# Graph layer: ten of sixteen tiles looked up by products instead of eight, with masks, picks and copies rearranged

## Chip, core and metric

The kernel runs on one core of one Trainium2 chip. The metric is the device time of one execution in microseconds (us). The engines are TensorE (PE; its weight loads are PEld), VectorE (DVE), ScalarE (ACT), GpSimd (POOL) and SyncE (SP); "ACTq" and "SPq" in a row are the queues on which ACT and SP issue DMAs.

## What is computed

A pre-norm graph network of two layers over 6250 nodes of width 512 and 100000 edges sorted by destination. The stage that this case is about needs, for each edge, the source's and the destination's attention terms of 8 heads:

```python
h = jax.nn.leaky_relu(feat @ W.T + b, negative_slope=NEG_SLOPE).reshape(N, NUM_HEADS, OUT_DIM)
e_src = jnp.sum(h * w_att_src, axis=-1)
e_dst = jnp.sum(h * w_att_dst, axis=-1)
e = jax.nn.leaky_relu(e_src[src] + e_dst[dst], negative_slope=NEG_SLOPE)
m = jax.ops.segment_max(e, dst, num_segments=N)
ex = jnp.exp(e - m[dst])
s = jax.ops.segment_sum(ex, dst, num_segments=N)
a = ex / s[dst] * dist
out = jax.ops.segment_sum(h[src] * a[:, :, None], dst, num_segments=N)
```

A second layer then takes means of neighbours' rows and two 512x512 products, and normalises. The inputs are x, src, dst and the edge attributes `dist`.

## The kernel before

The program has four parts in time: the projection of the 49 node tiles (128 nodes each), then the **edge-term stage** (`e_src[src]` and `e_dst[dst]`), then the softmax over the edges of each destination by scans, and then two walks over 392 pairs of edge tiles that gather rows of the node table and sum them by destination.

Edges lie in 784 tiles of 128, worked in 49 **groups** of 16 tiles (`TPC` = 49, `CHUNKS` = 16). In each group:

- **Source terms, fetched.** For `FETCHED` = 8 of the 16 tiles POOL issues one indirect DMA each (line 637, `es_r<-es_tab,st_i`). SP moves a finished group into place (`move`, line 543) and loads the indices of the group after next (`hand`, line 539). Two buffers alternate.
- **Source terms, picked.** For the other `PICKED` = 8 tiles PE makes them by products. A node number is split into a low part (below 256, two halves `q`) and a block number (`BLOCKS` = 25). DVE compares broadcast rows of low parts (`vrow`) and of block numbers (`rrow`) with node numbers and gets one-hot masks `ohv` (two, line 1457) and `ohr` (25 rows, line 1458). PE adds for each tile one product with `only` (25 rows, 200 columns; line 1004), which puts -1e38 wherever the block is another, and six products with the three bf16 parts of the node table (line 1007). DVE takes the maximum over the 25 blocks of two tiles at once (line 1474). The results of two tiles fill one PSUM bank: `PIECES` = 4 banks.
- **Destination terms.** DVE compares the broadcast row `drow` of 2048 destinations with the first node tile `lo` of the group (`ohd`, line 1450), PE makes 16 small products (line 993). Where a group crosses into further node tiles, up to `hi`, DVE makes one more mask per crossing (`ohx`, one buffer, line 1454) and PE 16 more products (`extra`). There are 48 crossings over the 49 groups; the late groups have up to two each, the early ones none or one. DVE then reduces the group's terms (line 1469).
- **Rows.** ACT issues three broadcast loads per group (`rows`, lines 705, 707 and 709: `drow`, `vrow`, `rrow`) into the buffer of the group's parity `k`, and for that waits on `q_e`, which counts the groups whose masks are made.

DVE's order is one after another: `hots(i)` makes all masks of group i, the crossings included, and then `collect(i - 1)` reduces group i - 1. PE's order is destination terms of group i, then its picks. In groups 2 to 5 DVE also makes a quarter each of `same` (lines 1432 and 1434) between masks and reductions.

Ahead of the stage PE transposes the edge attributes in 16 pieces (line 972, two banks in turn) and DVE copies them to `coef` (line 1371). Behind it the softmax begins with 13 pieces of four groups: DVE adds source and destination terms (line 1515), applies the leaky slope (line 1518) and runs a forward scan (line 1506); then come scans over the whole row (line 1533). The sum of a piece waits for the move of its groups' fetched terms (`es_mv`).

Of the kernel before, what the change touches and what calls it, by code (L numbers as in the profile page):

```python
# [52 lines left out]
PICKED = 8  # L53
# [19 lines left out]
def gnn_kernel(nc, x, src, dst, dist, w0t, b0, att_src, att_dst, wst, wnt, bias, gamma, beta, out):  # L73
# [17 lines left out]
    with ctx:  # L91
        def sb(name, shape, dt=F32):
            return ctx.enter_context(nc.sbuf_tensor(name, shape, dt))
# [39 lines left out]
        only = sb("only", [32, SPREAD], BF16)  # L133
# [55 lines left out]
        def cells(buf, first, n, dt):  # L189
            return buf[:, first:first + n // 2].bitcast(dt)  # L190
# [10 lines left out]
        ohx = cells(ex_buf, 2 * GROUP, GROUP, BF16)  # L201
        vrow = [cells(ex_buf, 5 * GROUP // 2 + k * PICKED * P // 2, PICKED * P, BF16) for k in range(2)]
        rrow = [cells(scan, CHUNK // 2 + k * PICKED * P // 2, PICKED * P, BF16)[0:BLOCKS, :] for k in range(2)]
        ohr = [cells(scan, CHUNK // 2 + (2 + k) * PICKED * P // 2, PICKED * P, BF16)[0:BLOCKS, :] for k in range(2)]
# [115 lines left out]
        def nodes_of(eng, i):  # L320

            lo, hi = (eng.value_load(tile_row[0:1, bass.ds(2 * i + q, 1)], min_val=0, max_val=NT - 1) for q in (0, 2))
            return eng.snap(lo), eng.snap(hi)

# [64 lines left out]
        def from_tile(d, first):  # L389

            return not isinstance(d, int) or d >= first
# [186 lines left out]
        def _(pool):  # L578
# [13 lines left out]
            only_f = md[0][0:BLOCKS, 0:SPREAD]  # L592
# [6 lines left out]
            pool.tensor_copy(only[0:BLOCKS, :], only_f).then_inc(late_pad, 1)  # L599
# [76 lines left out]
        def _(act):  # L676
# [37 lines left out]
            groups(act, rows, 2)  # L714
# [189 lines left out]
        def _(pe):  # L904
# [93 lines left out]
            def pick(i, k, n):  # L998
                if not isinstance(i, int) or i >= 1:
                    pe.wait_ge(v_e, (PIECES + 1) * (i - 1) + n + 2)  # L1000
                for t in range(2):
                    o = ps[n][:, t * SPREAD:(t + 1) * SPREAD]
                    edges = slice((2 * n + t) * P, (2 * n + t + 1) * P)
                    mm(o, ohr[k][:, edges], only[0:BLOCKS, :], start=True, stop=False, skip_group_check=True)
                    for q in range(2):
                        for m in range(3):
                            last = mm(o, ohv[k][q][:, edges], es3[:, (3 * q + m) * SPREAD:(3 * q + m + 1) * SPREAD],  # L1007
                                      start=False, stop=(q == 1 and m == 2), skip_group_check=True)
                last.then_inc(p_e, 1)

            def edge_terms(i, k):
                lo, hi = nodes_of(pe, i)
                pe.wait_ge(q_d, i + 1)
                if not isinstance(i, int) or i >= 2:
                    pe.wait_ge(v_e, (PIECES + 1) * (i - 2) + 1)
                own_terms(i, k, ohd[k], lo, True).then_inc(p_d, 1)

                def extra(d):
                    pe.wait_ge(q_x, d)
                    own_terms(i, k, ohx, d, False).then_inc(p_x, 1)  # L1020
                rest_of(pe, lo, hi, extra)
                pe.wait_ge(q_e, i + 1)
                for n in range(PIECES):
                    pick(i, k, n)

# [157 lines left out]
        def _(dve):  # L1183
# [182 lines left out]
            n = 4  # L1366
            for b in range(8):
                for q in range(2):
                    dve.wait_ge(e_tr, n + 1)
                    o = coef[:, 0:TILES * HEADS].rearrange("p (a b h) -> p b h a", b=8, h=HEADS)[:, b, 4 * q:4 * q + 4, :]  # L1370
                    copy(o, ps[4 + n % 2][:, 0:4 * ROWS].rearrange("p (h a) -> p h a", h=4)).then_inc(e_ev, 1)
                    n += 1


# [72 lines left out]
            def hots(i, k):  # L1447
                lo, hi = nodes_of(dve, i)
                dve.wait_ge(row_in[k], 24 * (i - k) + 48)
                ts(ohd[k], drow[k], node_f[:, bass.ds(lo, 1)], None, ALU.is_equal).then_inc(q_d, 1)  # L1450

                def extra(d):
                    dve.wait_ge(p_x, d)
                    ts(ohx, drow[k], node_f[:, bass.ds(d, 1)], None, ALU.is_equal).then_inc(q_x, 1)
                rest_of(dve, lo, hi, extra)
                for q in range(2):
                    ts(ohv[k][q], vrow[k], node_f[:, q:q + 1], None, ALU.is_equal)
                ts(ohr[k], rrow[k], node_f[0:BLOCKS, 0:1], None, ALU.is_equal).then_inc(q_e, 1)

            def collect(i, k):  # L1460

                last = NT - 1
                if isinstance(i, int) and i == TPC - 1:
                    dve.wait_ge(p_x, NT)
                else:
                    hi = dve.value_load(tile_row[0:1, bass.ds(2 * i + 2, 1)], min_val=0, max_val=last)
                    dve.wait_ge(p_x, dve.snap(hi) + 1)
                dve.wait_ge(p_d, i + 1)
                dve.tensor_reduce(ed_e[:, bass.ds(i * P, P)].rearrange("p (t h) -> p t h", h=HEADS),
                                  ps[6 + k][:, 0:3 * P].rearrange("p (t m h) -> p t h m", m=3, h=HEADS), AX.X,  # L1470
                                  ALU.add).then_inc(v_e, 1)
                for n in range(PIECES):
                    dve.wait_ge(p_e, PIECES * i + n + 1)
                    dve.tensor_reduce(
                        es_all[:, bass.ds(i * P + n * 2 * HEADS, 2 * HEADS)],
                        ps[n][:, 0:2 * SPREAD].rearrange("p (t r) -> p t r", r=BLOCKS), AX.X,
                        ALU.max).then_inc(v_e, 1)

            def step(i, k):
# [3 lines left out]
                if not isinstance(i, int) or i >= 1:  # L1483
                    collect(i - 1, 1 - k)
# [5 lines left out]
            collect(TPC - 1, 0)  # L1490
# [257 lines left out]
```

## Time and profile before

| | us |
|---|---|
| median of 3 runs | 3310.05 (3306.38 to 3316.54) |
| the profiled execution | 3318.13, of which the trace's span is 3316.3 |
| POOL's fetches of the edge-term stage | 273.8 to 810.2 |
| PE's products of that stage | 297.9 to 737 |
| first row of the scan over the whole row of edges | 816.74 |

The page gives busy time by engine over the whole program. Since the engines' parts differ by stage, the edge-term stage is read from the trace between 260 and 820 us. In a timeline row the first number is the start in us from the span's beginning, the second the busy time in us, and a bracket tells how long the engine sat idle before and what ended that.

### The profile page before, as it was taken

What the parts mean: (1) busy time and instruction counts of PE and PEld (TensorE: products, weight loads), DVE (VectorE), ACT (ScalarE), POOL (GpSimd) and SP (SyncE); (2) the same over time, 40 slices, a digit from 0 to 9 for tenths busy, and PEclk for the clock granted to TensorE, in tenths of its full rate; (3) what the DMA queues carried; (4) which work ended last, traced back from release to release, by engine and by line L of the source; (5) the groups of instructions that cost most, each with busy time, mean ns of one, the idle gap of its engine ahead of it and who ended that gap; (6) DMA issues with size and microseconds to landing.
All of it is one profiled execution on the core that took longest, in us unless ns stands there. A gap on an engine that the chain in (4) does not pass through costs nothing.

```text
span 3316.3 us, 69830 instructions
## 1 busy us (share of the span) xinstructions
PE 2734.7 (82%) x11615; PEld 1538.8 (46%) x11616; DVE 2160.7 (65%) x4390; ACT 1319.3 (40%) x3738; POOL 2308.8 (70%) x2074
## 2 busy tenths in 40 slices
PE   6887999871499999999999966677788888888997
PEld 2434776550255555555555433334444444444443
DVE  7786665454766666666666765556667777666665
ACT  2330000001345555555666653334444454444443
POOL 3556777775477777777777648887878877766561
PEclk9997998775699999999999985557788999989898
DMA  4553443320367777777777766566666677656552
GB/s 116 136 148 91 118 120 95 77 47 6 111 197 203 214 216 221 229 230 233 239 240 231 228 217 172 170 172 180 187 203 200 201 213 218 201 177 191 165 176 90
DMA packets 237136, 570.23 MB, mean 172 GB/s; under 512 B 69163, under 2 KB 69164, under 8 KB 236970
## 3 DMA queue, kind: packets, MB, share of 16 engines
q0 software_dynamic: 137984, 412.77, 44.4%
q10 hardware_dynamic: 65538, 132.16, 12.1%
q1 hardware_dynamic: 33576, 24.88, 2.7%
q8 instruction: 12, 0.20, 0.0%
q14 instruction: 26, 0.21, 0.0%
HBM read 515.71 MB, written 52.54 MB: 171 GB/s over the span
## 4 chain that ended last, share of the span: by engine, by line
PE 40%; issue 19%; POOL 13%; DVE 11%; DMA 9%; DVEq 3%; ACT 2%; ACTq 1%; POOLq 0%; SPq 0%
PE bank L1095 11%; PE bank L1059 11%; POOL es_r L637 9%; PE bank L1130 7%; DMA g_ring<-h_tab,idx_ring 6%; PE bank L1139 5%; POOL g_ring L656 4%; PE bank L1128 2%; PE bank L958 2%; DVE st L1204 1%; PE bank L1061 1%; DMA xt<-x 1%; DVE lo_r L1676 1%; DVE ohr_rest L1445 1%; DVE hn L1628 1%
## 5 line engine op out<-in xcount | busy, mean ns | idle before, releaser
L656 POOL DMA_INDIRECT g_ring<-h_tab,idx_ring x1568 | 1771.7, 1130 | 672.2 <-issue 406.1
L1059 PE MATMUL bank<-msg,oh_rest 128*128 x1560 | 855.2, 637 | 69.8 <-DVE oh_rest L1445 53.8
L828 ACT ACTIVATE hi_r<-g_ring (+1 forms) x392 | 414.3, 1058 | 624.7 <-PE bank L1095 325.9
L1676 DVE TENSOR_TENSOR lo_r<-g_ring,hi_r (+1 forms) x392 | 480.2, 1225 | 199.4 <-ACT hi_r L828 180.6
L1095 PE MATMUL bank<-hi_r,ohr_rest 128*128 x780 | 424.5, 544 | 188.2 <-DVE ohr_rest L1445 187.9
L751 ACT ACTIVATE msg<-g_ring,coef (+1 forms) x1572 | 418.2, 336 | 284.4 <-SPq L562 164.8
L637 POOL DMA_INDIRECT es_r<-es_tab,st_i x392 | 408.1, 1041 | 131.1 <-issue 128.1
L1061 PEld LDWEIGHTS bank<-ex_buf,oh_rest 128*128 128x128 f32 x1560 | 296.4, 190 | 373.2 <-issue 373.2
L1599 DVE TENSOR_TENSOR msg<-g_ring,coef (+1 forms) x393 | 377.6, 961 | 134.6 <-SPq L562 84.9
L1445 DVE TENSOR_SCALAR oh_rest<-iod,dst_e 128x128 f32<-128x128 f32 x780 | 237.9, 314 | 213.1 <-PE bank L1061 180.6
L1445 DVE TENSOR_SCALAR ohr_rest<-iod,dst_e 128x128 fp32r<-128x128 f32 x780 | 213.6, 296 | 238.5 <-PE bank L1095 216.3
L1095 PE MATMUL bank<-lo_r,ohr_rest 128*128 x780 | 352.1, 451 | 0.0
L1095 PEld LDWEIGHTS bank<-hi_r,ohr_rest 128*128 128x128 f32 x780 | 169.5, 217 | 367.0 <-issue 345.4
L1007 PE MATMUL bank<-es,g_ring 128*128 128x200 bf16 x2352 | 302.0, 271 | 0.0
L1059 PEld LDWEIGHTS bank<-msg,oh_rest 128*128 128x128 f32 x1560 | 235.1, 190 | 85.9 <-issue 85.1
L1130 PE MATMUL bank<-scan,hT 128*128 128x512 f32 x392 | 230.7, 743 | 0.0
L1061 PE MATMUL bank<-ex_buf,oh_rest 128*128 x1560 | 222.6, 215 | 0.0
L723 ACT COPY ex_buf<-edf 128x512 f32<-128x512 f32 (+1 forms) x13 | 8.2, 633 | 535.8 <-DVE edf L1518 535.8
L1007 PEld LDWEIGHTS bank<-es,g_ring 128*128 128x128 bf16 x2352 | 197.7, 104 | 47.5 <-issue 11.8
L728 ACT COPY idx_ring<-src_e (+1 forms) x800 | 145.6, 184 | 137.9 <-DVE scan L1533 49.1
L1095 PEld LDWEIGHTS bank<-lo_r,ohr_rest 128*128 128x128 f32 x780 | 174.6, 224 | 43.9 <-issue 22.5
L958 PE MATMUL bank<-g_ring,hT 128*128 128x512 f32 x392 | 183.7, 614 | 0.0
(187 smaller groups left out, 2820.1 us busy)
## 6 DMA issues: line engine op xcount, KB each, us to landing
ex_buf<-node_tab ACTq DMA_DIRECT2D x49, 512.0 KB
g_ring<-h_tab,idx_ring POOLq DMA_INDIRECT x1568, 3.8
xt<-x ACTq DMA_DIRECT2D x94, 256.0 KB, 3.7
h_tab<-ho SPq DMA_DIRECT2D x49, 256.0 KB, 2.9
ex_buf<-low_rows ACTq DMA_DIRECT2D x49, 256.0 KB
x_tab<-hn ACTq DMA_DIRECT2D x49, 256.0 KB, 4.2
h_tab<-ho ACTq DMA_DIRECT2D x49, 256.0 KB
ho<-h_tab ACTq DMA_DIRECT2D x49, 256.0 KB, 4.2
```

The costliest lines, as they stand in the source:

```text
L637: pool.indirect_dma_start(es_r[k][:, c * HEADS:(c + 1) * HEADS], None, es_tab, bass.IndirectOffsetOnAxis(ap=st_i[k][:, c:c + 1], axis=0)). ...
L656: pool.indirect_dma_start(g_ring[:, k * GW + t * DIM:k * GW + (t + 1) * DIM], None, table, bass.IndirectOffsetOnAxis(ap=idx_ring[:, 2 * m ...
L751: last = act.activation(msg[:, bass.ds((u % WEIGHED) * GW + col, HEAD_DIM)], g_ring[:, bass.ds((u % RING) * GW + col, HEAD_DIM)], ACT.Copy ...
L828: act.activation(ring(hi_r, u, WORK, GW), ring(g_ring, u, RING, GW), ACT.Copy).then_inc(hi1, 1)
L1007: last = mm(o, ohv[k][q][:, edges], es3[:, (3 * q + m) * SPREAD:(3 * q + m + 1) * SPREAD], start=False, stop=(q == 1 and m == 2), skip_gro ...
L1059: mm(ps[k][:, :], one_hot[:, :], msg[:, bass.ds((u % WEIGHED) * GW + t * DIM, DIM)], start=start, stop=True, skip_group_check=True)
L1061: return mm(ps[2 + k][:, 0:EW], one_hot[:, :], ex_buf[:, bass.ds((2 * u + t) * EW, EW)], start=start, stop=True, skip_group_check=True)
L1095: last = mm(ps[k][:, :], one_hot[:, :], part[:, bass.ds((u % WORK) * GW + t * DIM, DIM)], start=start and part is hi_r, stop=True, skip_gr ...
L1130: last = mm(ps[6 + k][:, :], hT[k][:, c * P:(c + 1) * P], ws[:, c * DIM:(c + 1) * DIM], start=False, stop=False)
L1445: return ts(o, iod[k][:, :], dst_e[:, bass.ds(2 * u + t, 1)], None, ALU.is_equal)
L1599: tt(msg[:, bass.ds((u % WEIGHED) * GW, heads * HEAD_DIM)].rearrange("p (a e) -> p a e", e=HEAD_DIM), g_ring[:, bass.ds((u % RING) * GW, h ...
L1676: tt(ring(lo_r, u, WORK, GW), ring(g_ring, u, RING, GW), ring(hi_r, u, WORK, GW).bitcast(F32), ALU.subtract).then_inc(lo1, 1)
```

## The change

`PICKED` goes from 8 to 10, so that POOL fetches six tiles per group and PE picks ten, in five banks. The block masks `rrow`, `ohr` and `only` have 128 rows in place of 25. PE's order within a group becomes picks first, destination terms behind them. The crossing masks have two buffers, and DVE makes them after `collect(i - 1)`. `collect` reduces the picks first and the destination terms last. ACT waits, before it loads the rows of group i, for the end of `collect(i - 2)` (`v_e`) and no longer for the masks of group i - 2. The 16 copies of the edge attributes move from DVE to ACT.

```diff
-PICKED = 8
+PICKED = 10
...
-        only = sb("only", [32, SPREAD], BF16)
+        only = sb("only", [P, SPREAD], BF16)
...
-        ohx = cells(ex_buf, 2 * GROUP, GROUP, BF16)
+        ohx = [cells(ex_buf, 2 * GROUP + PICKED * P, GROUP, BF16), cells(g_ring, past + 2 * PICKED * P, GROUP, BF16)]
...
+        def extras_of(eng, lo, hi, body):
...
+            with eng.If(lo < hi):
+                body(second, 0, second)
+                eng.nop()
+            with eng.If(lo + 1 < hi):
+                body(third, 1, second)
+                eng.nop()
...
             def rows(i, k):
 
                 if not isinstance(i, int) or i >= 2:
-                    act.wait_ge(q_e, i - 1)
+                    act.wait_ge(v_e, (PIECES + 1) * (i - 1))
...
                 act.dma_start(rrow[k], block_rows[bass.ds(i, 1), 0:PICKED * P]
-                              .to_broadcast([BLOCKS, PICKED * P])).then_inc(row_in[k], 16)
+                              .to_broadcast([P, PICKED * P])).then_inc(row_in[k], 16)
...
-            groups(act, rows, 2)
+            rows(0, 0)
+            rows(1, 1)
+            n = 4
+            for b in range(8):
+                for q in range(2):
+                    act.wait_ge(e_tr, n + 1)
...
+                    act.copy(o, ps[4 + n % 2][:, 0:4 * ROWS].rearrange("p (h a) -> p h a", h=4)).then_inc(e_ev, 1)
+                    n += 1
...
             def edge_terms(i, k):
                 lo, hi = nodes_of(pe, i)
-                pe.wait_ge(q_d, i + 1)
-                if not isinstance(i, int) or i >= 2:
-                    pe.wait_ge(v_e, (PIECES + 1) * (i - 2) + 1)
-                own_terms(i, k, ohd[k], lo, True).then_inc(p_d, 1)
-
-                def extra(d):
-                    pe.wait_ge(q_x, d)
-                    own_terms(i, k, ohx, d, False).then_inc(p_x, 1)
-                rest_of(pe, lo, hi, extra)
                 pe.wait_ge(q_e, i + 1)
                 for n in range(PIECES):
                     pick(i, k, n)
+                pe.wait_ge(q_d, i + 1)
+                if from_tile(i, 2):
+                    pe.wait_ge(v_e, (PIECES + 1) * (i - 1))
+                own_terms(i, k, ohd[k], lo, True).then_inc(p_d, 1)
...
             def step(i, k):
-                hots(i, k)
+                lo, hi = nodes_of(dve, i)
+                hots(i, k, lo)
                 if isinstance(i, int) and 2 <= i < 6:
                     same_part(i - 2)
-                if not isinstance(i, int) or i >= 1:
-                    collect(i - 1, 1 - k)
+                if from_tile(i, 1):
+                    collect(i - 1, 1 - k, lo)
+                extras(k, lo, hi)
```

ACT's queue in the kernel before, behind the loads of groups 0 and 1 (`node_tab` fills `drow`, `low_rows` fills `vrow`, `block_rows` fills `rrow`); the wait is on the masks' count `q_e`:

```order
L329 UNCONDITIONAL_BRANCH
L329 ISA
L705 ISA [waits q_e]
L705 DMA ex_buf<-node_tab 128x2048
L707 DMA ex_buf<-low_rows 128x1024
L709 DMA scan<-block_rows 25x1024
```

The same place in the changed kernel:

```order
L738 COPY coef<-bank 128x4x98 [waits e_tr] x16
L740 UNCONDITIONAL_BRANCH
L740 ISA
L722 ISA [waits v_e]
L722 DMA ex_buf<-node_tab 128x2048
L724 DMA ex_buf<-low_rows 128x1280
L726 DMA scan<-block_rows 128x1280
```

The attribute copies now stand ahead of the loop, the loads wait on DVE's reductions (`v_e`), and the two pick loads are longer.

DVE in the loop of the kernel before, from the load of `lo` and `hi` to the first crossing mask of a group:

```order
L322 ISA
L322 TENSOR_LOAD tile_row
L322 ISA x3
L322 TENSOR_LOAD tile_row
L322 ISA x2
L1450 ISA [waits row_in1]
L1450 TENSOR_SCALAR ex_buf<-ex_buf,node_f 128x2048
L336 COMPARE_AND_BRANCH
L337 ISA
L337 UNCONDITIONAL_BRANCH
L1454 ISA [waits p_x]
L1454 TENSOR_SCALAR ex_buf<-ex_buf,node_f 128x2048
```

DVE in the loop of the changed kernel, from the end of `collect` through the two crossing masks:

```order
L1491 REGISTER_ALU [waits p_d]
L1492 ISA [waits p_x]
L1492 TENSOR_REDUCE edf<-bank 128x128
L329 COMPARE_AND_BRANCH
L1479 ISA [waits p_x]
L1479 TENSOR_SCALAR ex_buf<-ex_buf,node_f 128x2048
L329 UNCONDITIONAL_BRANCH
L332 COMPARE_AND_BRANCH
L1479 ISA [waits p_x]
L1479 TENSOR_SCALAR g_ring<-ex_buf,node_f 128x2048
```

The crossing masks moved from the head of a group's masks to behind the last reduction of the group before, into two buffers; the loads of the next `lo` and `hi` and the next `hots`, which waits on `row_in`, follow them.

## Rows read from the trace of the kernel before

**Rows 1.** The page: span, and busy time of each engine

```profile
span 3316.3 us, 69830 instructions
PE 2734.7 (82%) x11615; PEld 1538.8 (46%) x11616; DVE 2160.7 (65%) x4390; ACT 1319.3 (40%) x3738; POOL 2308.8 (70%) x2074
```

**Rows 2.** The fetches' line: min/median/max ns, first and last start in us

```profile
L637 POOL DMA_INDIRECT es_r<-es_tab,st_i x392: 941/947/3178, 273.8 to 809.2; - x196
```

**Rows 3.** Timeline around the last terms and the softmax's first pieces

```profile
736.69 0.57 DVE L1474 TENSOR_REDUCE edf<-bank 128x16 f32<-128x400 f32 x1 [1.04 <-PE bank L1007]
...
738.53 0.67 DVE L1515 TENSOR_TENSOR edf<-edf 128x512 f32<-128x512 f32 x1
...
764.07 0.69 DVE L1515 TENSOR_TENSOR edf<-edf 128x512 f32<-128x512 f32 x1
...
814.18 0.29 DVE L1515 TENSOR_TENSOR edf<-edf 128x128 f32<-128x128 f32 x1 [7.38 <-issue]
...
816.74 13.22 DVE L1533 TENSOR_TENSOR_SCAN edf<-same,edf 128x6272 f32<-128x6272 bf16 x1
```

**Rows 4.** Waits from 300 to 740 us: total, times, longest

```profile
DVE ex_buf L1454 <- PE bank L993: 77.7, 12, 8.7
```

**Rows 5.** Timeline of PE and DVE in one group, clock full

```profile
483.29 1.02 PE L993 MATMUL bank<-ed,ex_buf 128*128 x32
...
484.25 0.26 PE L1004 MATMUL bank<-only,scan 25*128 25x200 bf16 x1
484.44 0.69 PE L1007 MATMUL bank<-es,g_ring 128*128 128x200 bf16 x6
485.06 0.25 PE L1004 MATMUL bank<-only,scan 25*128 25x200 bf16 x1
...
485.66 0.75 DVE L1450 TENSOR_SCALAR ex_buf<-ex_buf,node_f 128x2048 bf16<-128x2048 int16 x1 [1.48 <-issue]
...
486.33 0.75 DVE L1454 TENSOR_SCALAR ex_buf<-ex_buf,node_f 128x2048 bf16<-128x2048 int16 x1
...
486.99 0.88 DVE L1457 TENSOR_SCALAR g_ring<-ex_buf,node_f 128x1024 bf16<-128x1024 bf16 x2
...
487.79 0.47 DVE L1458 TENSOR_SCALAR scan<-scan,node_f 25x1024 bf16<-25x1024 bf16 x1
...
488.19 0.54 DVE L1469 TENSOR_REDUCE edf<-bank 128x384 f32 x1
...
488.65 1.51 DVE L1474 TENSOR_REDUCE edf<-bank 128x400 f32 x3
```

**Rows 6.** Timeline of PE at half clock, two tiles one after the other

```profile
612.42 0.34 PE L1004 MATMUL bank<-only,scan 25*128 25x200 bf16 x1 [1.44 <-DVE edf L1474]
...
613.81 0.34 PE L1004 MATMUL bank<-only,scan 25*128 25x200 bf16 x1
```

**Rows 7.** Timeline: last mask of a group, first load that it releases

```profile
524.55 0.47 DVE L1458 TENSOR_SCALAR scan<-scan,node_f 25x1024 bf16<-25x1024 bf16 x1
...
525.19 0.34 ACTq L705 DMA_DIRECT2D ex_buf<-node_tab  x1
```

**Rows 8.** Stretches of two groups' loads: busy times, PEclk, DMA share, GB/s

```profile
526.00:529.80 3.80, 3.64 (x55) 2.67 (x55) 2.07 (x4) 0.00 (x0) 2.88 (x4) 1.00 0.87 233
...
612.50:616.10 3.60, 3.60 (x19) 2.26 (x20) 3.60 (x8) 0.00 (x0) 3.09 (x2) 0.50 0.86 235
```

**Rows 9.** Loads of 256 KB into xt, 100 to 260 us

```profile
DMA to landing us min/median/max: 2.5/2.8/3.3
```

**Rows 10.** Timeline ahead of the stage: transposes, copies, first mask

```profile
266.83 1.03 PE L972 MATMUL bank<-ident,edf 98*128 98x98 f32 x8
...
271.65 1.46 DVE L1371 COPY coef<-bank 128x392 f32<-128x392 f32 x2
...
297.00 0.75 DVE L1450 TENSOR_SCALAR ex_buf<-ex_buf,node_f 128x2048 bf16<-128x2048 int16 x1 [1.55 <-issue]
```

**Rows 11.** Groups by line, 300 to 740 us: busy, mean ns, idle before

```profile
L1432 DVE TENSOR_TENSOR same<-scan 128x1568 bf16<-128x1568 int16 (+1 forms) x4 | 3.8, 961 | 0.0
```

More of the change, by code:

```diff
@@ L200, in gnn_kernel @@
                      for q, dt in ((0, I16), (1, BF16)))
-        ohx = cells(ex_buf, 2 * GROUP, GROUP, BF16)
-        vrow = [cells(ex_buf, 5 * GROUP // 2 + k * PICKED * P // 2, PICKED * P, BF16) for k in range(2)]
-        rrow = [cells(scan, CHUNK // 2 + k * PICKED * P // 2, PICKED * P, BF16)[0:BLOCKS, :] for k in range(2)]
-        ohr = [cells(scan, CHUNK // 2 + (2 + k) * PICKED * P // 2, PICKED * P, BF16)[0:BLOCKS, :] for k in range(2)]
+        vrow = [cells(ex_buf, 2 * GROUP + k * PICKED * P // 2, PICKED * P, BF16) for k in range(2)]
+        rrow = [cells(scan, CHUNK // 2 + k * PICKED * P // 2, PICKED * P, BF16) for k in range(2)]
+        ohr = [cells(scan, CHUNK // 2 + (2 + k) * PICKED * P // 2, PICKED * P, BF16) for k in range(2)]
         past = 2 * CHUNK - 2 * WORK * GW - 4 * DIM
@@ L323, in nodes_of @@
             return eng.snap(lo), eng.snap(hi)
+        def extras_of(eng, lo, hi, body):
+            second = nc.s_assert_within(lo + 1, 1, NT - 1, skip_runtime_bounds_check_because="lo < hi")
+            third = nc.s_assert_within(lo + 2, 2, NT - 1, skip_runtime_bounds_check_because="lo + 1 < hi")
+            with eng.If(lo < hi):
[4 more added lines that the diff above has]
+                eng.nop()
+            with eng.If(lo + 2 < hi):
+                with eng.Fori(lo + 3, hi + 1) as d:
+                    body(d, 1, d)
+                eng.nop()
+            eng.nop()
         def groups(eng, body, peeled):
@@ L598, in _ @@
             pool.wait_ge(late_pad, 3)
-            pool.tensor_copy(only[0:BLOCKS, :], only_f).then_inc(late_pad, 1)
+            pool.tensor_copy(only[:, :], only_f).then_inc(late_pad, 1)
             pool.wait_ge(late_pad, 4)
@@ L1003, in pick @@
                     edges = slice((2 * n + t) * P, (2 * n + t + 1) * P)
-                    mm(o, ohr[k][:, edges], only[0:BLOCKS, :], start=True, stop=False, skip_group_check=True)
+                    mm(o, ohr[k][:, edges], only[:, :], start=True, stop=False, skip_group_check=True)
                     for q in range(2):
@@ L1363, in _ @@
             head_sums(NT - 1, 0, NT // 2)
[L1366 to L1372, printed above, removed]
             dve.wait_ge(b_mm, 1)
@@ L1445, in one_hot, with hots, extras, extra @@
                 return ts(o, iod[k][:, :], dst_e[:, bass.ds(2 * u + t, 1)], None, ALU.is_equal)
-            def hots(i, k):
-                lo, hi = nodes_of(dve, i)
+            def hots(i, k, lo):
                 dve.wait_ge(row_in[k], 24 * (i - k) + 48)
[L1450 to L1455, printed above, removed]
                 for q in range(2):
                     ts(ohv[k][q], vrow[k], node_f[:, q:q + 1], None, ALU.is_equal)
[L1458 to L1471, printed above, removed]
+                ts(ohr[k], rrow[k], node_f[:, 0:1], None, ALU.is_equal).then_inc(q_e, 1)
+                ts(ohd[k], drow[k], node_f[:, bass.ds(lo, 1)], None, ALU.is_equal).then_inc(q_d, 1)
+            def extras(k, lo, hi):
+                def extra(d, q, before):
+                    dve.wait_ge(p_x, before)
+                    ts(ohx[q], drow[k], node_f[:, bass.ds(d, 1)], None, ALU.is_equal).then_inc(q_x, 1)
+                extras_of(dve, lo, hi, extra)
+            def collect(i, k, hi):
                 for n in range(PIECES):
@@ L1477, in collect @@
                         ALU.max).then_inc(v_e, 1)
+                dve.wait_ge(p_d, i + 1)
+                dve.wait_ge(p_x, hi + 1)
+                dve.tensor_reduce(ed_e[:, bass.ds(i * P, P)].rearrange("p (t h) -> p t h", h=HEADS),
+                                  ps[6 + k][:, 0:3 * P].rearrange("p (t m h) -> p t h m", m=3, h=HEADS), AX.X,
+                                  ALU.add).then_inc(v_e, 1)
             def step(i, k):
[L1480 removed]
+                lo, hi = nodes_of(dve, i)
+                hots(i, k, lo)
                 if isinstance(i, int) and 2 <= i < 6:
                     same_part(i - 2)
[L1483 to L1484 removed]
+                if from_tile(i, 1):
+                    collect(i - 1, 1 - k, lo)
+                extras(k, lo, hi)
             dve.wait_ge(b_code, 1)
@@ L1489, in _ @@
             groups(dve, step, 6)
-            collect(TPC - 1, 0)
+            collect(TPC - 1, 0, NT - 1)
             dve.memset(ex3[:, :, HEADS:EW], 1.0)
```

14 lines of the change are left out of this document (12 added, 2 removed).

## The prediction

> **What bounds the kernel now.** I read the page first [rows 1]: no engine is busy all the time, so the shares over the whole program decide nothing, and the change touches one stage only. I then read that stage. The fetches of POOL run without a real pause from 273.8 to 809.2, 392 in number, 1.369 us from start to start, against a median of 0.947 us busy [rows 2]. PE and DVE are done with all products and reductions at 737.26 (the last reduction starts at 736.69 and takes 0.57) [rows 3]. Behind it the softmax's pieces run on DVE 2.55 us apart (the first sum at 738.53, the eleventh at 764.07), and then stop: the thirteenth, which needs the last fetch, is at 814.18, 5 us behind the last fetch's start, and the scan over the whole row begins at 816.74 [rows 3]. So POOL sets the end of this stage, and PE with DVE have about 45 us to spare: without waiting for POOL the thirteenth sum would stand at 738.53 + 12 x 2.55 = 769.1. What follows 816.74 is not touched by the change, so the question is only what becomes of 816.74. A difference within 0.3% (10 us) is about what a measurement of this kernel can't tell from none.
>
> **What it takes from POOL.** Six fetches in place of eight per group: 49 x 6 = 294. At 1.369 us they end at 273.8 + 402 = 676. If what goes beyond 1.25 us each is a stall per group and not per fetch, at about 687. Either way POOL has over 120 us less to do, and the thirteenth sum could stand near 691. That is the gain, and it counts only if PE and DVE are done 31 us (12 pieces) ahead of it, at 660. They had until 778 before.
>
> **What it does to PE.** The tile period at full clock is 0.81 us (484.25 to 485.06), and the six products of 128 rows need 0.088 us each ((0.69 - 0.25) / 5), but the first stands 0.19 us behind the product with 25 rows [rows 5]. Seven products at the even pace would be 0.62 us. I take the steps at the 25-row product as gone, so ten tiles are 6.2 us where eight were 6.5. If the steps stay, ten are 8.1 us. The Trainium skill, "TensorE: Matmul & The Clock Gate", section "LDWEIGHTS (loading the stationary operand)", says that a weight load is timed by its columns and not by its rows; by that alone 128 rows would buy nothing and the 8.1 us would hold. Destination terms cost 0.48 us per mask (32 products in 0.96, 483.29 to 484.25) [rows 5]. A group with two crossings is then 6.2 + 3 x 0.48 = 7.6 us at full clock. At half clock a tile took 1.39 us before [rows 6]; with even products I expect 1.2, so a group of two crossings takes about 13.8 us.
>
> **What it does to DVE.** From the spacings in [rows 5]: a mask of 1024 costs 0.40 us, one of 2048 costs 0.67, so one of 1280 costs 0.47. The masks of a group are 3 x 0.47 + 0.67 = 2.08 us. Five pick reductions at 0.48 (three in 1.51 with their tail) and one of destination terms at 0.46 are with the tail 2.95 us. Crossing masks are 0.67 each. The waits of DVE for PE at crossings, 77.7 us in 12 waits [rows 4], go: a crossing mask is now made once PE is done with the group before. That would be a good exchange if nothing else were late.
>
> **What is late next: the rows.** Before, the loads for group i were released by the masks of group i - 2 [rows 7] and needed at the masks of group i, a whole group later, and I see no wait for them in the trace. Now they are released by the end of `collect(i - 2)`. But DVE's very next work behind `collect(i - 2)` is the crossing masks of group i - 1 (0 to 1.3 us) and then `hots(i)`, which needs these loads. There is no work in between that could hide them. DVE is in order, so `collect(i - 1)`, the crossings of group i and all later reductions are queued behind this wait, and PE has only the products of group i - 1 to do (masks made, 7.6 us) before it waits too. The changed code makes the whole stage a chain: loads, masks, reductions, loads.
>
> The length of the load: ACT issues 0.17 us behind the release (525.02 to 525.19), the traffic starts 0.81 us later (526.00) [rows 7, 8], and three loads of 512, 256 and 50 KB kept the queues busy for 3.8 us at 233 GB/s, other traffic included; another group's, with PE at half clock, 3.6 us at 235 [rows 8]. A load of 256 KB lands 2.8 us behind its issue in the stage before [rows 9]. The new loads are 512, 320 and 320 KB (`rrow` goes to 128 rows of 1280), 1180 in place of 838 thousand bytes. From the 256 KB load: 2.8 + (1180 - 262) / 233 = 6.7 us, and with ACT's 0.17 some 6.8 us from the end of `collect` to the first mask. Its bounds: 4.8 us if the added bytes and the completion cost nothing (0.17 + 4.61, the time to 529.80), and 8.0 us if the rate falls to 190 GB/s.
>
> **The period.** 6.8 + 2.08 + 2.95 = 11.8 us per group. Against it, what PE needs: it can begin group i + 1 when `collect(i)` has reduced the first piece, 0.6 us behind the masks of group i + 1, and must be done when the last reduction is due, 11.8 + 2.5 = 14.3 us behind them. It has 13.7 us and needs 7.6 at full clock and 13.8 at half. Since PE idles 4 us per period at full clock, and in the kernel before the clock stood at half in stretches around such waits [rows 6], I expect a good part of the stage at half clock. But it costs next to nothing, because PE is not what the chain waits for.
>
> **The start.** PE's first transposes of attributes are done at 267.9 while DVE comes to copy them only at 271.65 [rows 10], since it ends the projection first. ACT is free by then. I take 5 us off the start of the masks: 292 in place of 297.00 [rows 10] (bounds: 0, and 6). Group 0 is done at about 305, its products mostly at half clock.
>
> **The sum.** Last but one `collect`: 305 + 47 x 11.8 + 6 (DVE's parts of `same` in four groups, 0.96 for the compare [rows 11] and some 0.6 for the rest) = 866. The last group has no loads ahead of it but PE's products behind the masks: 9 us, between 7 at full clock and 13 at half. So 875. From there the pieces run unhindered, since POOL has long been done: 1.27 + 12 x 2.55 + 2.56 (814.18 to 816.74) = 34.4 us [rows 3]. The scan begins at 909 in place of 816.74: **+93 us**. The profiled execution took 3318.13 us, so 3411 there; it lay 8 us above the median of 3310.05, so on the median 3403.
>
> **Rivals.** (1) The loads are shorter than I think. The break-even is a period of (816.74 - 34.4 - 9 - 6 - 305) / 47 = 9.8 us, which is a load of 4.8 us, my lower bound. For it speaks that peaks within a load are faster than its mean, against it that both loads of [rows 8] have the same mean. The time would lie between 3310 and 3360. The Trainium skill, "DMA: Bandwidth & Descriptors", section "Bandwidth", gives 341 GB/s for a load of 1 MB; by that figure the traffic would be an estimated 3.5 us, the period about 10.3 and the time about 3332, and the 233 to 235 GB/s of the rows speak against it.
>
> (2) The load is hidden after all, and PE or DVE is the bound. This is the other side: faster. Its place is the first mask of each group; it decides if the rows land before DVE is through with the crossing masks, within 1.3 us of the release, or if the release comes earlier than I read it. Then a group costs PE 6.2 + 2 x 0.48 on average (one crossing) = 7.2 us and DVE 2.08 + 2.95 + 0.67 and the load of `lo` and `hi`, about 6.8: the last `collect` at 305 + 48 x 7.3 = 655, the scan near 693 with POOL ending at the same time, so -123 us: 3187. With the steps of the 25-row product still there it is 9.1 us per group, the scan at 776, -41 us: 3269. Both sizes speak for what the change could be worth, and nothing in the order of DVE's instructions speaks for it.
>
> (3) PE at half clock becomes the bound, and the loads are at their upper end. With 1.39 us per tile as in [rows 6] a group of two crossings is 15.7 us. About 14.6 us on average would add 130 us to mine: 3535. Against it: such a PE would never idle, and in the kernel before it came back to full clock while it worked without a pause. A load of 8.0 us alone gives a period of 13.0 and 3460.
>
> **Chances.** The chain of loads, masks and reductions with a load of 5.8 to 7.6 us, 3355 to 3440: 0.70. Rival 1: 0.13, a third of it within 10 us of no change. Rival 2: 0.07. Rival 3 and slow loads: 0.10. The range of 3320 to 3450 leaves out rival 2, the larger part of rival 3, and the lowest part of rival 1. Faster by over 0.3%: 0.07. Within: 0.04. Slower: 0.89.
>
> **What would show it.** In the changed profile each group's first mask on DVE should wait about 5.5 to 6.8 us for `row_in`, shown as a wait for a DMA or as "issue"; the loads' issues should stand 0.2 us behind the destination reduction; the period from one group's first mask to the next should be 11.8 us; POOL should end near 680; the wait at crossing masks should be gone, and PE should show gaps of several us before the first pick. The tile period at full clock should be 0.62 us (0.81 if the steps stay). Ahead of the stage ACT should copy from about 268. The pieces should run 2.55 us apart to the end. I am wrong if the period is below 9.8 us, most of all if first masks do not wait for their rows.

## The result, and the profile after

| | us |
|---|---|
| before, median of 4 runs | 3308.22 (3298.32 to 3316.54) |
| after, median of 4 runs | 3401.36 (3396.35 to 3406.44) |
| after over before | 1.0283, 95% interval 1.0252 to 1.0314 |
| predicted | 3403 (3320 to 3450), slower with 0.89 |
| profiled execution after | 3397.76, of which the span is 3395.8 |

The span grew by 79.5 us and the median by 93: the profiled execution of the kernel before lay 10 us above its median, that of the kernel after 4 us below. The scan over the whole row begins 85.0 us later (901.74 in place of 816.74 in [rows 3]), and what follows it took 5.5 us less. This rest was between 2484 and 2509 us long in the runs of this study, with no order that follows the changes in the stage, so 5.5 is within its scatter. Of the 85 us, 4.6 lie ahead of the stage: the projection ended later in this execution (the first transpose of attributes stands at 271.45 and not at 266.83). In e14, the same kernel once more, it stands at 266.75. So some 80 us are what the change did.

The page of the kernel after, its first lines, answers to [rows 1]:

```profile
span 3395.8 us, 71125 instructions
PE 2747.9 (81%) x12301; PEld 1659.3 (49%) x12302; DVE 2182.7 (64%) x4423; ACT 1330.9 (39%) x3754; POOL 2198.2 (65%) x1976
```

POOL lost 110 us of work, and the kernel is slower: nothing on this line says so. The fetches' line (min/median/max ns, first and last start) answers to [rows 2]:

```profile
L654 POOL DMA_INDIRECT es_r<-es_tab,st_i x294: 940/944/1431, 278.4 to 664.1; - x147
```

The 294 fetches end 145 us sooner than the 392 did. The waits of the kernel after from 290 to 900 us (total, times, longest) tell what took POOL's place; they answer to [rows 4]:

```profile
DVE g_ring L1471 <- DMA scan<-block_rows: 274.8, 47, 6.8
...
PE bank L1033 <- DVE edf L1486: 146.2, 47, 5.1
```

DVE waits 47 times, once in each group but the first two, for the last of the three row loads. The wait at crossing masks, 77.7 us before, is gone from the list. PE waits behind it. One period in the timeline of DVE and of ACT's queue, against [rows 5] and [rows 7]:

```profile
581.92 0.54 DVE L1492 TENSOR_REDUCE edf<-bank 128x384 f32 x1
582.38 0.73 DVE L1479 TENSOR_SCALAR ex_buf<-ex_buf,node_f 128x2048 bf16<-128x2048 int16 x1
589.03 1.02 DVE L1471 TENSOR_SCALAR g_ring<-ex_buf,node_f 128x1280 bf16<-128x1280 bf16 x2 [5.91 <-DMA scan<-block_rows]
589.96 0.76 DVE L1472 TENSOR_SCALAR scan<-scan,node_f 128x1280 bf16<-128x1280 bf16 x1
590.64 0.79 DVE L1473 TENSOR_SCALAR ex_buf<-ex_buf,node_f 128x2048 bf16<-128x2048 int16 x1
591.35 2.48 DVE L1486 TENSOR_REDUCE edf<-bank 128x400 f32 x5
593.76 0.54 DVE L1492 TENSOR_REDUCE edf<-bank 128x384 f32 x1
...
582.63 0.34 ACTq L722 DMA_DIRECT2D ex_buf<-node_tab  x1
```

The reader sees the ring: the destination reduction ends at 582.46, ACT issues the first load 0.17 us later, DVE makes its one crossing mask and then stands for 5.91 us, the masks begin at 589.03, the reductions behind them at 591.35, and the next destination reduction ends at 594.30. The period is 594.30 - 582.46 = 11.84 us: load 6.57, masks 2.32, reductions 2.95.

PE in the same period, full clock:

```profile
584.69 0.25 PE L1033 MATMUL bank<-only,scan 128*128 128x200 bf16 x1
584.78 0.68 PE L1036 MATMUL bank<-es,g_ring 128*128 128x200 bf16 x6
585.29 0.25 PE L1033 MATMUL bank<-only,scan 128*128 128x200 bf16 x1
...
588.30 0.95 PE L1022 MATMUL bank<-ed,ex_buf 128*128 x32
591.97 0.35 PE L1033 MATMUL bank<-only,scan 128*128 128x200 bf16 x1 [2.72 <-DVE edf L1486]
592.11 1.21 PE L1036 MATMUL bank<-es,g_ring 128*128 128x200 bf16 x6
593.11 0.37 PE L1033 MATMUL bank<-only,scan 128*128 128x200 bf16 x1
```

A tile takes 0.60 us at 2.4 GHz (0.81 before [rows 5]) and the product behind the one of `only` starts 0.09 us later, not 0.19. Behind the idle 2.7 us the clock is at its half: 592.11 to 593.28 and on, 1.17 us per tile. The end of the stage answers to [rows 3]:

```profile
866.34 0.56 DVE L1492 TENSOR_REDUCE edf<-bank 128x128 f32<-128x384 f32 x1 [0.28 <-PE bank L1022]
...
868.16 0.67 DVE L1534 TENSOR_TENSOR edf<-edf 128x512 f32<-128x512 f32 x1
...
899.11 0.29 DVE L1534 TENSOR_TENSOR edf<-edf 128x128 f32<-128x128 f32 x1
...
901.74 13.22 DVE L1552 TENSOR_TENSOR_SCAN edf<-same,edf 128x6272 f32<-128x6272 bf16 x1
```

The thirteenth sum no longer waits for a fetch. The softmax's pieces now run one after the other and all lie behind the last reduction.

### The profile page after: what moved, and what is told of

It is laid out like the page before. It is cut to its first block, busy times and chain, and to the rows that moved or that the text cites. A ratio compares the mean times of both kernels' runs of the same rounds, so it can differ in the third digit from the quotient of the medians.

```text
span 3395.8 us, 71125 instructions
## 1 busy us (share of the span) xinstructions
PE 2747.9 (81%) x12301; PEld 1659.3 (49%) x12302; DVE 2182.7 (64%) x4423; ACT 1330.9 (39%) x3754; POOL 2198.2 (65%) x1976
## 4 chain that ended last, share of the span: by engine, by line
PE 42%; issue 15%; DVE 15%; DMA 14%; DVEq 5%; POOL 4%; ACT 2%; ACTq 2%; POOLq 0%; SPq 0%
PE bank L1125 13%; PE bank L1089 10%; DMA scan<-block_rows 7%; PE bank L1160 7%; DMA g_ring<-h_tab,idx_ring 6%; PE bank L1169 5%; POOL g_ring L673 4%; PE bank L987 2%; PE bank L1158 2%; DVE edf L1486 2%; DVE st L1234 1%; DVE ohr_rest L1466 1%; PE bank L1091 1%; DMA xt<-x 1%; DVE lo_r L1695 1%
## 5 line engine op out<-in xcount | busy, mean ns | idle before, releaser
L1036 PE MATMUL bank<-es,g_ring 128*128 128x200 bf16 x2940 | 375.5, 284 | 0.0
L654 POOL DMA_INDIRECT es_r<-es_tab,st_i x294 | 293.4, 998 | 95.9 <-issue 88.8
L1036 PEld LDWEIGHTS bank<-es,g_ring 128*128 128x128 bf16 x2940 | 311.6, 113 | 13.3
L1033 PE MATMUL bank<-only,scan 128*128 128x200 bf16 x490 | 140.2, 286 | 158.9 <-DVE edf L1486 146.2
L1471 DVE TENSOR_SCALAR g_ring<-ex_buf,node_f 128x1280 bf16<-128x1280 bf16 x98 | 50.9, 561 | 276.6 <-DMA scan<-block_rows 274.8
```

Source lines behind the costliest of these rows:

```text
L654: pool.indirect_dma_start(es_r[k][:, c * HEADS:(c + 1) * HEADS], None, es_tab, bass.IndirectOffsetOnAxis(ap=st_i[k][:, c:c + 1], axis=0)). ...
```

## The experiments

All ratios are to the kernel before on the same chip, with 95% intervals. "Period" is the mean distance of the destination reductions from group 0 to group 48, 48 groups. The runs come from three comparisons (e1 to e4, e7 to e10, e11 to e14), in which the kernel before took 3302.52, 3303.22 and 3295.54 us; the kernel after took 3401 in its own and 3381 beside e11 to e13. A plain difference of times from different comparisons can be off by 10 to 20 us, so the start of the scan over the whole row stands beside it.

### e1: the release alone

```diff
-                    act.wait_ge(v_e, (PIECES + 1) * (i - 1))
+                    act.wait_ge(q_e, i)
```

ACT waits only until the masks of group i - 1 are made (which are also made after those of group i - 2), not for reductions and crossing masks.

> The changed kernel with one line altered: the row loads of group i are released by the masks of group i - 1 (its pick masks counted in q_e), which stand behind the crossing masks of group i - 2 on DVE, and no longer by the end of collect(i - 2). Everything else stays. Theory (chain of loads): the reductions (2.95 us) and the last mask (0.67) leave the chain, so a group takes the load (6.57 us from release to first mask in the changed kernel) and the three pick masks (1.6), 8.2 us in place of 11.87. 48 groups give about -160 us: the scan over the whole row near 741 us in place of 901.74, and 3240 in all (3225 to 3260), which is below the kernel before. Rival (PE at half clock or DVE's own work bounds the stage): the period stays above 11 us and the time within 20 us of 3401.

Measured: 3330.55 (3310 to 3346.5), ratio 1.0081 (1.0053 to 1.0110). 71 us of the 93 are gone (67 by the start of the scan, 834.21 for 901.74), so the late release was most of the loss. But the forecast for this run was 90 us too low: the period is 10.3 us, not some 8. Its waits, from 290 to 900 us:

```profile
DVE edf L1486 <- PE bank L1036: 122.5, 183, 2.3
...
PE bank L1033 <- issue: 86.6, 40, 2.5
...
DVE g_ring L1471 <- issue: 51.6, 43, 2.1
```

The row loads do not stand there any more. Now DVE waits for PE, and PE stands 2.2 us in 40 groups for nothing that the profile shows:

```profile
582.26 0.95 PE L1022 MATMUL bank<-ed,ex_buf 128*128 x32
...
585.53 0.26 PE L1033 MATMUL bank<-only,scan 128*128 128x200 bf16 x1 [2.32 <-issue]
```

### e2: the loads in two parts

The loads for the picks (`vrow`, `rrow`) come first, released a group earlier, and `drow` has its own semaphore. To make room for it, `v_go` is merged into `p_go`, for which no engine waits, and `b_tr` into `b_mm`, which is counted ahead of the stage; this holds in e7, e9 and e11 to e13 too.

```diff
-                    act.wait_ge(v_e, (PIECES + 1) * (i - 1))
+                    act.wait_ge(q_e, i - 1)
...
+                    act.wait_ge(q_e, i)
+                act.dma_start(drow[k], node_tab[bass.ds(i * GROUP, GROUP)].rearrange("(a n) -> a n", a=1)
+                              .to_broadcast([P, GROUP])).then_inc(drow_in[k], 16)
```

> The changed kernel with the loads split: low parts and block numbers of group i are released by the pick masks of group i - 2, as in the kernel before, and only the destinations' row by the pick masks of group i - 1; it has semaphores of its own. Theory: both loads are then hidden, since the destinations' row alone should take about 3.5 us and has 5 us or more. The stage is bound by DVE and PE together, 7.4 to 8.0 us per group; the last reduction ends near 690, the scan starts near 722, the whole takes 3220 (3200 to 3240). Rival (the loads matter only as long as reductions stand in the chain): no better than with the release by the masks of group i - 1, 3240 or more.

Measured: 3326.16 (3311 to 3339), ratio 1.0062 (1.0030 to 1.0095), period 10.26: as e1. The forecast missed by over 100 us, for the same reason: with the rows there early, the stand of PE remains (86.4 us in 40 waits) and the loads no longer matter.

### e3: the kernel before with the late release alone

```diff
-                    act.wait_ge(q_e, i - 1)
+                    act.wait_ge(v_e, (PIECES + 1) * (i - 1))
```

> The kernel before with one line altered: the row loads of group i are released by the end of collect(i - 2), as in the changed kernel. Eight picks, 25-row masks and the old order stay. Theory: a load of 838 thousand bytes needs about 5.1 us from release to first mask, then 1.9 to 2.6 of masks and 2.4 of reductions: 9.4 to 10.1 us per group, over 11 in the dozen groups that wait for PE at a second crossing. The last reduction ends near 806 in place of 737, and since POOL's end hides what comes before 782, the scan starts near 840 in place of 816.74: about +24 us, 3334 (3320 to 3350). Rival (the late release alone does no harm; more picks or the new order do): within 5 us of the kernel before.

Measured: 3364.16 (3360 to 3370), ratio 1.0185 (1.0137 to 1.0234), a larger loss than forecast. The wait appears in the kernel before too, with nothing else changed:

```profile
DVE ex_buf L1450 <- DMA scan<-block_rows: 252.0, 47, 5.8
```

The period is 10.99 us ((828.20 - 300.61) / 48) where it was 8.95 ((730.22 - 300.70) / 48), and the scan starts at 868.94. With the old 838 thousand bytes DVE came to its first mask 5.4 us behind the release (577.57 to 582.95), so the 342 thousand added bytes cost about 1.2 us of the 6.57.

### e4: 25 rows in the kernel after

`rrow`, `ohr` and `only` go back to 25 rows, as in the kernel before.

```diff
-                mm(o, ohr[k][:, edges], only[:, :], ...
+                mm(o, ohr[k][:, edges], only[0:BLOCKS, :], ...
```

> The changed kernel with block numbers, their masks and the product with them on 25 rows again; ten picks and the late release stay. Theory: the load shrinks by 264 thousand bytes, 1.1 us at 233 GB/s, while PE's tiles go from 0.60 back to 0.81 us at full clock, for which PE has room: a period of 10.7 us in place of 11.87, about -55 us, 3347 (3330 to 3365). Rival (PE is what the chain waits for): slower than the changed kernel by up to 2 us per group, 3401 to 3500.

Measured: 3470.16 (3460 to 3487), ratio 1.0503 (1.0439 to 1.0566), period 13.07. The rival was right. A tile is 0.81 us at full clock and 1.39 at half. Behind a stand of 2.3 us:

```profile
584.60 0.34 PE L1033 MATMUL bank<-only,scan 25*128 25x200 bf16 x1 [2.33 <-issue]
...
585.99 0.34 PE L1033 MATMUL bank<-only,scan 25*128 25x200 bf16 x1
```

Seven of the ten tiles behind that stand are at half clock. DVE now waits for PE's picks between its reductions, where it waited 5.0 us in all in the kernel after:

```profile
DVE edf L1486 <- PE bank L1036: 105.9, 101, 2.3
```

It still waits 224.9 us for rows, so the slow tiles add to the chain of the loads. PE had little room in the kernel after: the 128 rows are worth 69 us there (68 by the start of the scan, 969.39 for 901.74).

### e7: TensorE's table reads behind its picks

The stand of PE follows `lo, hi = nodes_of(pe, i)`, two reads of a table into registers at the head of each group. In the kernel before, the reads stood behind the 56 pick products of the group before; with the picks first, only the destination products lie ahead of them, here 0.95 us of work. e7 is e2 with the reads moved:

```diff
             def edge_terms(i, k):
-                lo, hi = nodes_of(pe, i)
                 pe.wait_ge(q_e, i + 1)
                 for n in range(PIECES):
                     pick(i, k, n)
+                lo, hi = nodes_of(pe, i)
```

> The kernel of e2 (three row loads in two parts, each released as soon as its buffer has been read) with one thing moved: TensorE reads the two node numbers of a group from the table behind that group's 70 pick products, not at the head of the group. Theory: the 2.3 us in which TensorE stood still between the destination products of one group and the first pick of the next (86 us in e1 and e2) are the two table reads, which only 0.95 us of queued products cover; behind the picks 6 us of products cover them. Then the gap goes, the clock does not fall in it, the period falls from 9.3 to 10.3 us to about 8.3 (ten tiles at 0.60, one destination product group of 0.95, branches and handshakes), and the time is 3225 to 3260, faster than both kernels. Rival: the gap is the branches around the extra nodes or the handshake with VectorE's masks; then it stays and the time is 3326, as e2. Second rival: the gap was cover for VectorE, which takes its place with 122 us of waits turned into work: 3290.

Measured: 3217.23 (3208 to 3225), ratio 0.9717 (0.9680 to 0.9755), **faster than both kernels**. The moved reads alone are worth 109 us over e2 (112 by the start of the scan, 717.77 for 829.74), and more than forecast (3225 to 3260). The same place in the timeline:

```profile
569.34 1.04 PE L1025 MATMUL bank<-ed,ex_buf 128*128 x32
...
570.83 0.26 PE L1036 MATMUL bank<-only,scan 128*128 128x200 bf16 x1 [0.45 <-issue]
```

The period is 7.90 us. The windows from 300 to 680 us, of e7 and below of e2 (length, busy times of PE, PEld, DVE, ACT and POOL, PEclk, DMA share, GB/s):

```profile
300.00:680.00 380.00, 346.16 (x4898) 330.53 (x4896) 292.44 (x537) 0.00 (x0) 278.28 (x275) 1.00 0.50 150
```

```profile
300.00:680.00 380.00, 301.33 (x3629) 288.53 (x3628) 232.35 (x411) 0.00 (x0) 275.53 (x273) 0.87 0.42 120
```

With the stand goes the half clock: 1.00 in place of 0.87. In the same 380 us PE makes 4898 products in place of 3629. The stand and the clock went together, and no run parts their shares of the 109 us. This is the second rival of the prediction (3187, if the load is hidden and PE the bound) come true in another kernel.

### e8: only the reads moved, late release kept

> The kernel after, with only the two table reads of TensorE behind the picks; the row loads are still released by the last sum of the group before. Theory: the load of the rows (6.4 us from issue to landing) ends last in each group, and TensorE's gap lies inside that wait, so nothing is won: 3401, within 0.3% of the kernel after, and VectorE still waits about 275 us for the rows. Rival: the gap is on the path of each group even here (TensorE's destination products come later because of it); then up to 2.3 us times 48 = 110 us go, 3290.

Measured: 3401.09 (3390 to 3405), ratio 1.0287 (1.0249 to 1.0324), the kernel after. The same edit that is worth 109 us in e7 is worth nothing here, since the wait for rows covers it:

```profile
DVE g_ring L1471 <- DMA scan<-block_rows: 274.7, 47, 7.2
```

### e9: VectorE's table reads behind its masks too

> As e7, and VectorE too reads its two node numbers later, behind the three masks for the picks instead of ahead of them (in e2 VectorE stood 1.1 us ahead of each first mask without waiting for anything shown, 57 us in all). Theory: TensorE can start its picks 1 us sooner, period about 7.6 us, 3200 to 3230. Rival: TensorE's ten tiles at 0.60 and the destination products set the period by themselves (7.0 to 8.3 us), and the reads only stand in another place: within 0.3% of e7. Where the clock is at half (1.17 us per tile) a period is over 12 us, and then neither helps.

Measured: 3221.31 (3214 to 3226), ratio 0.9732 (0.9694 to 0.9771): as e7, so the rival. DVE's own stands of 1.1 us before the masks are gone (54.5 us in e7, 1.7 here), and they had cost nothing. That PE sets the pace is borne out by e12: two tiles fewer, at 0.60 us each, take 1.18 us off the period.

### e12 and e13: what the other parts are worth with the path clear

e12 is e7 with `PICKED = 8`:

> e7 with eight tiles of a group picked instead of ten; GpSimd fetches the other eight, as in the kernel before. Theory: GpSimd's fetches bound this stage in the kernel before (they ended at 810, the scan began at 816.74); they end there again, all that VectorE and TensorE gained is hidden, and the time is that of the kernel before, 3290 to 3310. Then the two extra picked tiles are worth 80 us once the row loads and the table reads are off the path. Rival: less work per group on TensorE matters more (six tiles' worth of time less per period): faster than 3217.

Measured: 3300.61 (3285 to 3314), ratio 1.0011 (0.9977 to 1.0045), as forecast. The period is 6.72 us. DVE's last destination reduction is at 627.77, a hundred us sooner than in the kernel before (730.22), and the time is the same, since POOL's last fetch still starts at 800.24 (809.2 before):

```profile
627.77 0.56 DVE L1496 TENSOR_REDUCE edf<-bank 128x128 f32<-128x384 f32 x1 [0.36 <-PE bank L1025]
```

Its last fetch and the scan, in the timeline:

```profile
800.24 0.94 POOL L655 DMA_INDIRECT es_r<-es_tab,st_i  x1 [0.30 <-issue]
807.74 13.22 DVE L1556 TENSOR_TENSOR_SCAN edf<-same,edf 128x6272 f32<-128x6272 bf16 x1
```

So with the loads and the reads off the path, the two extra picked tiles are worth 83 us (3300.61 for 3217.23; 90 by the start of the scan), as long as the 128 rows are there too (e13).

e13 is e7 with 25 rows as in e4:

> e7 with block numbers, their mask and their product on 25 rows, as in the kernel before. In e4 a tile took 0.81 us at full clock against 0.60 with 128 rows. Theory: TensorE sets e7's period of 7.8 us (it is busy some 90% of the stage at full clock), so ten tiles more at 0.21 make 9.9 us a group, 49 x 2.1 = 103 us, 3320. If the clock falls as well (1.39 a tile), 3400 or more. Rival: TensorE has room and the masks and reductions of VectorE set the pace: 3217 to 3230.

Measured: 3290.07 (3280 to 3302), ratio 0.9988 (0.9962 to 1.0015), 30 us below the forecast. The period is 9.49, 1.6 us more than e7's and not 2.1. From the first to the last tile of a group there are nine steps of 0.21 more, 1.85 us; behind the last tile's start the destination products come 0.11 us sooner than in e7 (0.71 for 0.82, mean of 48 groups) and the next group's first pick 0.15 us sooner behind these (1.50 for 1.65). 1.6 x 49 = 78, and the scan starts 80 us later (797.67 against 717.77). The clock stayed at 1.00. So ten picked tiles with 25 rows would only reach the kernel before.

### e10, e11 and e14: ScalarE's copies

e10 is the kernel after with the 16 copies back on DVE, e11 is e7 with the same, e14 the kernel after once more.

> The kernel after, with the 16 attribute copies given back to VectorE. The prediction put 5 us on this part. In the kernel after the first mask came at 296.65 us of the span, with VectorE's copies before at 297.00; ScalarE took 0.82 us for each copy and TensorE's transposes came 1.6 us apart at half clock. Theory now: TensorE's transposes set the pace on either engine, so the time is 3401, within 3 us of the kernel after. Rival (the prediction's step): 5 us slower, 3406.

> The fastest kernel so far (e7, 3217), with the 16 attribute copies back on VectorE. e10 against the kernel after was 14 us shorter, but its first mask came only 1.2 us earlier (295.43 against 296.65) and the scan over the whole row at the same 901.77; the rest of the 10 us of its span lay behind that scan, where nothing of the change works. Theory: the copies are worth 1 to 2 us on either engine, so 3216, within 0.3% of e7. Rival: the copies on ScalarE cost 10 to 14 us somewhere, and here 3205.

> The kernel after as it is, beside e11 to e13 and the kernel before on one chip. It was 3401.36 in its own comparison, and e10 (copies on VectorE) 3386.65 in another, 14.7 apart. Theory: with the copies on ScalarE it stays at 3395 to 3406, so the two kernels differ by about 0.3 to 0.4%. Rival: the difference was between the chips or hours of the two comparisons, and it comes out at 3387.

| | time | ratio | first transpose | first mask | between |
|---|---|---|---|---|---|
| before | 3308.22 | | 266.83 | 297.00 | 30.17 |
| e10, copies on DVE | 3386.65 | 1.0240 (1.0203 to 1.0278) | 265.35 | 295.43 | 30.08 |
| e11, copies on DVE | 3211.29 | 0.9736 (0.9685 to 0.9788) | 264.23 | 294.31 | 30.08 |
| after | 3401.36 | 1.0283 | 271.45 | 296.65 | 25.20 |
| e14, the same | 3381.15 | 1.0262 (1.0205 to 1.0318) | 266.75 | 291.94 | 25.19 |
| e7, copies on ACT | 3217.23 | 0.9717 | 268.25 | 293.46 | 25.21 |

e10 was forecast at 3401, with 3406 as the rival, e11 at 3216, e14 at 3395 to 3406; all three came out lower, e10 and e14 by more than 14 us. My readings of the first masks, that the engine makes no difference (296.65 against 297.00, ahead of e10) or 1 to 2 us (296.65 against 295.43, ahead of e11), were wrong: the projection ahead of them ended at another time in each run. Counted from the first transpose, the copies on ACT save some 4.9 us every time, and the prediction had said 5. The whole times can't show it: the kernel after itself came out at 3401 and at 3381 in two comparisons, and the ratios overlap. In e14 the scan starts at 892.01, 9.7 us sooner than in the kernel after, and 4.7 of them come from the start:

```profile
291.94 1.01 DVE L1471 TENSOR_SCALAR g_ring<-ex_buf,node_f 128x1280 bf16<-128x1280 bf16 x2 [1.44 <-issue]
```

## The prediction, step by step

The time came out 2 us from the forecast; several terms did not, and they partly cancel.

- **POOL**: predicted end 676 to 687; its last fetch started at 664.1. From 278.4 on, 294 fetches took 1.32 us each and not 1.369. It costs nothing, since POOL is far from the path.
- **Tile on PE**: predicted 0.62 us at full clock and 1.2 at half; measured 0.60 and 1.17. The steps at the 25-row product are gone: 0.10 us behind it (0.19 to 0.09) and 0.11 us ahead of it (the way of the six others to the next one, 0.62 to 0.51). e13 against e7 shows 73 us between the two kernels (80 by the start of the scan). The weight load itself is as long with 25 rows as with 128, and with 25 PEld stands still ahead of it; the rows are of e13 and of the kernel after:

```profile
567.28 0.09 PEld L1036 LDWEIGHTS bank<-only,scan 25*128 25x128 bf16 x1 [0.16 <-issue]
585.21 0.10 PEld L1033 LDWEIGHTS bank<-only,scan 128*128 128x128 bf16 x1
```

  The Trainium skill, "TensorE: Matmul & The Clock Gate", section "LDWEIGHTS (loading the stationary operand)", has weight loads timed by columns, not rows. The trace agrees for the load's own time, 0.09 and 0.10 us; what would follow from it alone, that the rows buy nothing, does not hold, since the cost lies in the steps around the load. What makes the steps was not tested.
- **Masks**: predicted 2.08, measured 2.32 in the period shown, and from 2.05 up in the others, with a median of 2.22 over the 47 periods and 2.18 in the mean without `same`. Reductions: 2.95, as said.
- **The load**: predicted 6.8 us from the end of `collect` to the first mask; measured 6.57 at 582, and 6.51 in the mean over the 47 periods (6.10 to 7.17). This is the term that was mis-sized: 0.3 us too long, with masks 0.1 too short. The 47 intervals of the stage took 552.9 us; less 6.0 for `same` they are 11.64 each and not 11.8, 7.7 us in all. In the chain of waits the load is the largest piece:

```profile
583.55 5.46 DMA scan<-block_rows
```

- **The rate of the load**: 218 GB/s while it ran, POOL's fetches included. They are the windows of one load and of the stage (columns as above, the last one GB/s):

```profile
583.40:588.90 5.50, 5.50 (x76) 5.39 (x74) 0.00 (x0) 0.00 (x0) 4.28 (x5) 0.89 0.78 218
300.00:860.00 560.00, 411.93 (x4886) 392.32 (x4884) 282.85 (x539) 0.00 (x0) 276.66 (x278) 0.84 0.38 104
```

  By the figure of the Trainium skill, "DMA: Bandwidth & Descriptors", section "Bandwidth", 341 GB/s for a load of 1 MB, the period would have been an estimated 10.3 us. The trace disagrees for these three broadcast loads: 218 GB/s, and a period of 11.64.

- **The start**: 5 us by the copies on ACT, measured 4.9 (see e14). In this run it was hidden by a projection that ended 4.6 us later, so the masks began at 296.65 and not at 292. Group 0 was done 10.3 us behind them and not 13: at 306.96, where I had 305. That the start came within 2 us of the forecast is luck: with the projection of the kernel before, the scan would have begun near 897, 12 us ahead of the forecast, and in e14 it began at 892.01.
- **The last group**: 9 us predicted, 7.0 measured (859.86 to 866.90); PE was at full clock from 861 on.
- **The tail**: 34.4 predicted, 34.8 measured (866.90 to 901.74), with pieces 2.65 us apart and not 2.55. They are 2.65 apart in the kernel before too; 2.55 was the mean with the first step of 1.4 us in it.
- **The sum**: 305 to 306.96, +2; the intervals with `same` 552.9 for 560.6, -7.7; the last group -2; the tail +0.4: 901.7 for 909. The profiled execution took 3397.8 for 3411: 7 us by these terms and 5.5 by the rest behind the scan. The median came closer than that, 3401 for 3403, by chance: I had taken 8 us off for the median, and this kernel's profiled execution lay 4 below its own.
- **The rivals**: the first needed a load of 4.8 us; in the trace it is 6.1 to 7.2. The second was held off by the wait alone, and e7 shows it. My figure for it, a period of 7.3 us and 3187, missed one thing that e1 and e2 brought out: the order "picks ahead of destination terms" strips the cover from PE's table reads. I had costed that reordering at nothing and named no work that hides it. It did not show in the kernel after only because the rows came later still. The third rival did not come: PE was at half clock for parts of each period (0.84 on average from 300 to 860), and the ring did not wait for it. It is near what e4 shows, where 1.39 us per tile made the period 13.07.

What the order of PE and the second crossing buffer are worth each by themselves was not tried.

## What to carry to other kernels

When a release moves from "read" to "everything behind it done", look at what the consumer does next on its in-order engine: if its very next work reads the new data, the whole latency of the transfer, here 6 us, goes into every period. When products are moved on an engine, look at the register reads and branches at the head of its loop: here they were nearly free behind 70 products and cost 2 us behind 32. And an edit that measures nothing may be covered by another wait; take that wait away before the edit is called worthless (e8 against e7).

## What was not expected of the hardware

- Two table reads and the branches around them left PE idle for 1.6 to 2.5 us ahead of a group's first pick with 16 to 48 small products before them (32 take 0.95 us); with the reads behind 70 pick products the idle time was 0 to 1.2 us. The clock followed: 0.87 with the stands, 1.00 without (e2, e7).
- A product with 25 rows among products with 128 adds 0.21 us per tile at full clock (0.81 for 0.60) and 0.22 at half (1.39 for 1.17), in e4 and e13.
- A copy of 128x392 from a PSUM bank took 0.82 us on ACT (kernel after) and 0.82 on DVE (kernel before), the medians of 16 each. ACT was the better place because it was free: its first copy starts 0.6 us behind the first transpose (271.45, 272.07) and DVE's 4.8 us behind (266.83, 271.65).
